# Cross-attention and a two-round mixture of experts on eight cores: weight splits move to ScalarE and GpSimd, VectorE steps take PSUM operands, three products use native fp32, and loads and score tiles are reordered

### Which function is being tuned?

```python
# x: (1, 2048, 256); ctx_768: (1, 1601, 192)
q = layernorm(x) @ Wq + bq                      # 256 x 256
k = ctx @ Wk + bk; v = ctx @ Wv + bv            # 192 x 256
out = softmax(q @ k.T / sqrt(32)) @ v @ Wo + bo # one head over 256 columns
x = x + tanh(g_xattn) * out
xf = layernorm(x)
for j in range(2):                              # two rounds over the same weights
    gate = xf @ router_W[j] + router_b[j]
    sel = top 2 of 6 of (gate + gate_bias[j])
    weights = softmax(where(sel, gate, -inf))
    h = xf @ exp_Wup[e] + exp_bup[e]            # six experts e, all for every token
    h = silu(h @ exp_Wg[e] + exp_bg[e]) * h
    combined = sum over e of weights[e] * (h @ exp_Wdown[e] + exp_bdown[e])
    s = (xf @ share_Wup + share_bup).reshape(-1, 2, 256)
    s = silu(s @ share_Wg + share_bg) * s
    y = xf + combined + (s @ share_Wdown + share_bdown).sum(axis=1)
    xf = y * rsqrt(mean(y * y) + 1e-6) * norm_w[j]
x = x + tanh(g_ffn) * xf
```

### What was edited?

- Weights of the feed-forward part: GpSimd makes all 22 low parts and VectorE none. Both lists follow one order, that in which TensorE uses the matrices (`SPLIT_ORDER`); six come before the second layer norm.
- VectorE steps with PSUM operands: the attention output with its residual stays in PSUM (`attended`) for the statistics and the norm, and ScalarE copies it to `x2` afterwards; the router's intermediate values lie partly in PSUM; two of the small steps of `inverse` become tensor_scalar.
- q, z and Wv Wo are one float32 matmul a chunk, with no split of `wa`; Wv Wo moves from ahead of z to behind the value transposes of tile 0.
- Context: VectorE makes both low parts of the transposed context, GpSimd the first block's high part and both halves of `yn`'s low part.
- Loads: x in one load with two tokens a partition, then Wq, the context and Wk by use; the columns load from ScalarE's queue. The transposed context lies block by block.
- Scores of the two tiles are interleaved (`SCORE_ORDER`). The matmuls at the start that use no data (`WARM_START`) go from 20 to 26.

```diff
+SPLIT_ORDER = [(0, 0), (1, 0), (0, 1), (1, 1), (1, 2), (2, 0), (3, 0), (2, 1), (0, 2), (4, 0), (3, 1), (1, 3),
+               (5, 0), (4, 1), (2, 2), (6, 0), (5, 1), (3, 2), (6, 1), (4, 2), (5, 2), (6, 2)]
+BEFORE_NORM = 6
...
-LN_BANKS, Q_BANKS, Z_BANKS, VO_BANK = (0, 3), (1, 2), (0, 3, 1), 7
+LN_BANKS, Q_BANKS, Z_BANKS, VO_BANK = (0, 3), (1, 2), (0, 3, 1), 6
 SCORE = ((4, 5, 6, 7), (0, 1, 2, 3))
+SCORE_ORDER = [(0, 0), (0, 1), (0, 2), (1, 0), (0, 3), (1, 1), (1, 2), (1, 3)]
...
-WARM_START, WARM_GAP, WARM_NORM = 20, 3, 16
+WARM_START, WARM_GAP, WARM_NORM = 26, 3, 16
...
+        wa = sb("wa", [P, WA])
...
+        xn_t = sb("xn_t", [P, C, TOK])
+        q32 = sb("q32", [P, C, TOK])
...
+        def router_part(first, square=False):
+            n = TILES * NE * (NE if square else 1)
+            part = ps[:, R_BANK, TOK + first:TOK + first + n]
+            if square:
+                return part.rearrange("p (t a b) -> p t a b", t=TILES, a=NE)
+            return part.rearrange("p (t a) -> p t a", t=TILES)
+
+        g_ps, b_ps = (router_part(TILES * NE * i) for i in range(2))
+        gt_ps, eq_ps = (router_part(TILES * NE * (2 + NE * i), True) for i in range(2))
+        c_ps = router_part(TILES * NE * (2 + 2 * NE))
+
+
...
+        def attended(t):
+
+            return ps[:, OUT_BANK[t], TOK:TOK + D]
...
-            for t in range(TILES):
-                sp.dma_start(x_in[:, t, :], x[t * P:t * P + P, :]).then_inc(ld_x[t], 16)
-            sp.dma_start(wa_raw[:, ATT_PARTS[0]], w_att[:, ATT_PARTS[0]]).then_inc(ld_wa[0], 16)
-            sp.dma_start(colp[:], cols).then_inc(ld_cols, 16)
-            for n in (2, 3, 1):
-                sp.dma_start(wa_raw[:, ATT_PARTS[n]], w_att[:, ATT_PARTS[n]]).then_inc(ld_wa[n], 16)
+            sp.dma_start(x_in[:], x.rearrange("(p t) d -> p t d", t=TILES)).then_inc(ld_x, 16)
+            def attention_weights(n):
+                sp.dma_start(wa[:, ATT_PARTS[n]], w_att[:, ATT_PARTS[n]]).then_inc(ld_wa[n], 16)
+
+            def context_block(b):
+                lo, hi = SB[b]
+                sp.dma_start(y_raw[:, 2 * lo:2 * hi], ctxT[:, 2 * lo:2 * hi]).then_inc(ld_y[b], 16)
+
+            attention_weights(0)
+            context_block(0)
+            attention_weights(1)
+            context_block(1)
+            context_block(2)
+            context_block(3)
+            for h in range(2):
+                sp.dma_start(yn_half(yn_raw[:, :, LO, :], h), yn_half(ctx, h)).then_inc(ld_yn[h], 16)
+            attention_weights(2)
+            attention_weights(3)
             sp.wait_ge(zeroed, 3)
             sp.dma_start(bo_rows[ONE_HI:ONE_HI + 1, D:C * D], b_o).then_inc(ld_bo, 16)
-            for b, (lo, hi) in enumerate(SB):
-                sp.dma_start(y_raw[:, :, lo:hi], ctxT[:, :, lo:hi]).then_inc(ld_y[b], 16)
...
+            lo, hi = SB[0]
+            pool.wait_ge(ld_y[0], 16)
+            nc.gpsimd.tensor_copy(yk[:, Y:YB + 1, lo:hi], raw_block(0)).then_inc(y_hi[0], 1)
...
+            for h in range(2):
+                pool.wait_ge(yn_split_hi, h + 1)
+                nc.gpsimd.tensor_tensor(yn_half(yn[:, :, LO, :], h), yn_half(yn_raw[:, :, LO, :], h), f(yn_half(yn[:, :, HI, :], h)),
+                                        ALU.subtract).then_inc(yn_split_lo, 1)
...
-            for m in range(WMATS[0]):
-                set_low(0, m)
-            set_low(2, 0)
+            for s, m in SPLIT_ORDER[:BEFORE_NORM]:
+                set_low(s, m)
             for t in range(TILES):
                 ln_root(1, t)
             pool.wait_ge(u_mm, TILES)
             nc.gpsimd.memset(acc[:, :, D:D + 1], float(np.sqrt(D * RMS_EPS))).then_inc(eps_done, 1)
-            set_low(2, 1)
-            set_low(2, 2)
-            for s in range(3, WSETS):
-                for m in range(WMATS[s]):
-                    set_low(s, m)
...
-            weights_high(0)
-            weights_high(2)
-            weights_high(3)
-            for c in range(C):
-                act.wait_ge(lnT_mm, c + 1)
-                nc.scalar.copy(xT_hi[:, c, :], ps[:, LN_BANKS[c], 0:TOK]).then_inc(lnT_hi, 1)
-            weights_high(1)
+            nc.scalar.dma_start(colp[:], cols).then_inc(ld_cols, 16)
+            act.wait_ge(lnT_mm, 1)
+            nc.scalar.copy(xn_t[:, 0, :], ps[:, LN_BANKS[0], 0:TOK]).then_inc(lnT_act, 1)
+            context_high(1)
             act.wait_ge(ld_cols, 16)
-            for c in range(C):
-                act.wait_ge(q_mm, c + 1)
-                nc.scalar.activation(q_hi[:, c, :], ps[:, Q_BANKS[c], 0:TOK], ACT.Identity,
-                                     bias=colp[:, BQ + c:BQ + c + 1]).then_inc(q_act, 1)
-            context_high(0)
-            context_high(1)
-            for part in (A, B, E):
+            act.wait_ge(q_mm, 1)
+            nc.scalar.activation(q32[:, 0, :], ps[:, Q_BANKS[0], 0:TOK], ACT.Identity, bias=colp[:, BQ:BQ + 1]).then_inc(q_act, 1)
+
+            def keys_high(part):
                 act.wait_ge(z_mm, part + 1)
                 nc.scalar.copy(zt[:, part, :], ps[:, Z_BANKS[part], 0:TOK]).then_inc(z_act, 1)
+
+            keys_high(A)
             context_high(2)
+            keys_high(B)
+            keys_high(E)
             context_high(3)
             rows_high(0)
-            rows_high(1)
             act.wait_ge(ld_rows, 16)
...
-            order = [(1, 0), (0, 0), (1, 1), (0, 1), (1, 2), (0, 2), (1, 3)]
-            order += [(s, m) for s in range(2, WSETS) for m in range(WMATS[s])]
+            def sets_high(first, end):
+                for s, m in SPLIT_ORDER[first:end]:
+                    set_high(s, m)
             exponent(0)
-            act.wait_ge(wvo_sum, 1)
-            nc.scalar.copy(wvo_hi[:], vo[:].rearrange("p (c n) -> p c n", c=C)).then_inc(wvo_act, 1)
+            rows_high(1)
             for i in range(4):
                 probs_high(0, i)
             exponent(1)
-
-            act.wait_ge(half_done, 1)
-            nc.scalar.activation(warm[:], half[:], ACT.Silu)
+            sets_high(0, 2)
             probs_high(1, 0)
             probs_high(1, 1)
             values_high(0)
             probs_high(1, 2)
             probs_high(1, 3)
-            for s, m in order[0:7]:
-                set_high(s, m)
+            act.wait_ge(wvo_sum, 1)
+            nc.scalar.copy(wvo_hi[:], ps[:, VO_BANK, :].rearrange("p (c n) -> p c n", c=C)).then_inc(wvo_act, 1)
+            sets_high(2, 3)
+
+            act.wait_ge(half_done, 1)
+            nc.scalar.activation(warm[:], half[:], ACT.Silu)
+            sets_high(3, 5)
             values_high(1)
-            for s, m in order[7:13]:
-                set_high(s, m)
+            sets_high(5, 11)
             def input_high(r, t):
                 act.wait_ge(xT_mm, TILES * r + t + 1)
                 nc.scalar.copy(xT_hi[:, :, t * P:t * P + P], turned(t)).then_inc(xs_act, 1)
+
+            def keep_attended(t):
+
+                act.wait_ge(xs_dve, TILES)
...
-            LATER = [18, 18, 19, 21, 21, 22, 22, 22, 22]
+            LATER = [14, 15, 17, 18, 19, 20, 21, 22, 22]
...
+                nc.vector.tensor_tensor(yk[:, Y_LO, lo:hi], raw_block(b)[:, 0], f(yk[:, Y, lo:hi]), ALU.subtract).then_inc(y_lo, 1)
+                nc.vector.tensor_tensor(yk[0:DR, YE, lo:hi], raw_block(b)[0:DR, 1], f(yk[0:DR, YB, lo:hi]),
+                                        ALU.subtract).then_inc(ye_lo, 1)
...
-            weights_low(0)
-            weights_low(2)
-            for c in range(C):
-                dve.wait_ge(lnT_hi, c + 1)
-                nc.vector.tensor_tensor(xT_lo[:, c, :], ps[:, LN_BANKS[c], 0:TOK], f(xT_hi[:, c, :]),
-                                        ALU.subtract).then_inc(lnT_lo, 1)
-            weights_low(1)
+            dve.wait_ge(lnT_mm, C)
+            nc.vector.tensor_copy(xn_t[:, 1, :], ps[:, LN_BANKS[1], 0:TOK]).then_inc(lnT_dve, 1)
+            dve.wait_ge(one_rows, 1)
+            context_low(0)
             dve.wait_ge(ld_cols, 16)
-            for c in range(C):
-                dve.wait_ge(q_act, c + 1)
-                nc.vector.scalar_tensor_tensor(out=q_lo[:, c, :], in0=ps[:, Q_BANKS[c], 0:TOK],
-                                               scalar=colp[:, BQ + c:BQ + c + 1], in1=f(q_hi[:, c, :]),
-                                               op0=ALU.add, op1=ALU.subtract).then_inc(q_dve, 1)
-
-            dve.wait_ge(wvo_mm, 1)
-            dve.wait_ge(ld_bo, 16)
-            nc.vector.tensor_tensor(vo[:], ps[:, VO_BANK, :], bo_rows[:], ALU.add).then_inc(wvo_sum, 1)
-            context_low(0)
-            dve.wait_ge(z_act, 1)
-            nc.vector.tensor_tensor(zt[:, A_LO, :], ps[:, Z_BANKS[A], 0:TOK], f(zt[:, A, :]), ALU.subtract).then_inc(z_dve, 1)
-            for part, rows_ in ((B, slice(DR, P)), (E, slice(ONE_LO, ONE_LO + 1))):
+            dve.wait_ge(q_mm, C)
+            nc.vector.tensor_scalar(q32[:, 1, :], ps[:, Q_BANKS[1], 0:TOK], colp[:, BQ + 1:BQ + 2], None, ALU.add).then_inc(q_dve, 1)
+            context_low(1)
+
```

(170 more changed lines are left out.)

98 lines of the change are left out of this document (27 added, 71 removed).

### What did one profiled run look like?

One profiled execution on the slowest core, in us unless ns is written; L12 is line 12 of the kernel. 1 busy time (PEld: TensorE's weight loads), 2 busy tenths in 40 slices (PEclk: granted clock), 3 DMA queues, 4 the chain that ended last, 5 costly groups with the idle time before them and its releaser, 6 DMA issues.

```text
span 127.9 us, 2343 instructions; the slowest of 8 cores (126.2 to 127.9 us)
## 1 busy us (share of the span) xinstructions
PE 113.0 (88%) x828; PEld 108.7 (85%) x828; DVE 98.6 (77%) x220; ACT 72.9 (57%) x158; POOL 45.0 (35%) x58
## 2 busy tenths in 40 slices
PE   6938998979999598919999999999999999999950
PEld 6838976969989498819999999997999999999940
DVE  0745699996877699999669976895288799687893
ACT  4045686769899357404776665524256757455530
POOL 7504637950089999952170040023000000000211
PEclk9996899999999959996899999999999999999998
DMA  4899998889992000000000000000000000000002
GB/s 94 168 256 311 281 342 198 260 149 344 379 416 90 0 0 0 0 0 0 5 0 0 0 5 0 0 0 3 0 5 0 0 0 5 0 3 0 0 0 82
DMA packets 5573, 10.86 MB, mean 85 GB/s; under 512 B 805, under 2 KB 4026, under 8 KB 5434
## 3 DMA queue, kind: packets, MB, share of 16 engines
q1 hardware_dynamic: 5562, 10.72, 28.4%
HBM read 10.45 MB, written 0.26 MB: 84 GB/s over the span
## 4 chain that ended last, share of the span: by engine, by line
PE 60%; DVE 16%; ACT 6%; POOL 5%; DMA 5%; issue 3%; SPq 2%; POOLq 1%; DVEq 0%; ACTq 0%
PE ps L941 48%; DMA wa_raw<-w_att 5%; POOL w_lo L421 4%; PE ps L1019 3%; DVE yk L632 3%; DVE w_lo L636 3%; PE ps L1054 2%; ACT pT_hi L507 2%; PE ps L1041 2%; PE ps L964 1%; DVE h_lo L783 1%; DVE state L731 1%; PE ps L1058 1%; PE ps L1088 1%; DVE rt_b L830 1%
## 5 line engine op out<-in xcount | busy, mean ns | idle before, releaser
L421 POOL TENSOR_TENSOR w_lo<-w_raw,w_hi 128x512 fp32r<-128x512 f32 x18 | 24.6, 1395 | 21.7 <-ACT w_hi L468 21.7
L783 DVE SCALAR_TENSOR_TENSOR h_lo<-ps,colp,h_hi 128x256 fp32r<-128x256 f32 x32 | 14.0, 478 | 9.4 <-ACT h_hi L546 9.3
L554 ACT ACTIVATE sg<-ps,colp 128x256 f32<-128x256 f32 x32 | 13.4, 472 | 11.6 <-PE ps L941 11.5
L546 ACT ACTIVATE h_hi<-ps,colp 128x256 fp32r<-128x256 f32 x32 | 13.5, 473 | 10.8 <-PE ps L941 10.8
L941 PE MATMUL ps<-xT_hi,w_hi 128*128 128x256 f32 x64 | 18.2, 304 | 0.4 <-ACT xT_hi L539 0.3
L941 PE MATMUL ps<-xT_hi,w_lo 128*128 128x256 f32 x64 | 17.9, 299 | 0.0
L941 PE MATMUL ps<-h_hi,w_hi 128*128 128x256 f32 x64 | 17.0, 288 | 0.0
L941 PE MATMUL ps<-h_hi,w_lo 128*128 128x256 f32 x64 | 16.8, 284 | 0.0
L941 PE MATMUL ps<-h_lo,w_hi 128*128 128x256 f32 x64 | 13.0, 284 | 3.6 <-DVE h_lo L783 3.6
L445 POOL TENSOR_TENSOR a_lo<-aa,a_hi 128x256 fp32r<-128x256 f32 x2 | 1.5, 742 | 41.5 <-ACT a_hi L565 41.5
L941 PE MATMUL ps<-w_hi,a_hi 128*128 128x256 f32 x56 | 14.5, 280 | 0.0
(11 more groups left out here) (157 smaller groups left out, 270.5 us busy)
## 6 DMA issues: line engine op xcount, KB each, us to landing
w_raw<-w_ffn SPq DMA_DIRECT2D x6, 768.0 KB, 12.5
y_raw<-ctxT SPq DMA_DIRECT2D x3, 400.0 KB, 7.9
w_raw<-w_ffn SPq DMA_DIRECT2D x1, 1024.0 KB, 6.9
wa_raw<-w_att SPq DMA_DIRECT2D x3, 256.0 KB, 5.5
yn_raw<-ctx SPq DMA_DIRECT2D x1, 672.0 KB, 10.8
yn_raw<-ctx SPq DMA_DIRECT2D x1, 576.0 KB, 11.2
y_raw<-ctxT SPq DMA_DIRECT2D x1, 402.0 KB, 9.1
wa_raw<-w_att SPq DMA_DIRECT2D x1, 384.0 KB, 6.5
```

The source lines that it names most:

```text
L421: nc.gpsimd.tensor_tensor(w_lo[s][:, mat(m)], w_raw[s][:, mat(m)], f(w_hi[s][:, mat(m)]), ALU.subtract).then_inc(w_split_lo[s], 1)
L546: nc.scalar.activation(h_hi[:, n % 2, c, :], ps[:, H_BANKS[n % 3], c * TOK:c * TOK + TOK], ACT.Identity, bias=colp[:, BU + C * k + c:BU + ...
L554: nc.scalar.activation(sg[:, n % 2, c, :], ps[:, G_BANKS[n % 2], c * TOK:c * TOK + TOK], ACT.Silu, bias=colp[:, BG + C * k + c:BG + C * k ...
L783: nc.vector.scalar_tensor_tensor(out=h_lo[:, n % 2, c, :], in0=ps[:, H_BANKS[n % 3], c * TOK:c * TOK + TOK], scalar=colp[:, BU + C * k + c ...
```

### What were the times without the change?

| | before |
|---|---|
| time, median of 2 runs | 131.63 us (131.1 to 132.16) |
| the profiled execution | 129.94 us, span 127.9 us on the slowest core |
| spans of the 8 cores | 126.2 to 127.9 us |
| busy: TensorE, VectorE, ScalarE, GpSimd | 113.0, 98.6, 72.9, 45.0 us |
| chain that ended last | PE 60%, DVE 16%, ACT 6%, POOL 5%, DMA 5% |
| TensorE busy, 40 to 45, 45 to 50, 50 to 55, 55 to 60 us | 3.59, 5.00, 3.66, 2.77 us |
| granted clock, 10 to 15 and 45 to 50 us | 0.66 and 0.69 |
| bytes moved by DMA | 10.86 MB, nearly all before 40 us |

### Did it help?

The edit saved 6.1% of the run time.

| | before | changed |
|---|---|---|
| time, median | 131.72 us (10 runs, 130.71 to 132.32) | 123.81 us (11 runs, 122.83 to 124.68) |
| ratio, 95% interval | | 0.9393 (0.9348 to 0.9439) |
| the profiled execution; its span on the slowest core | 129.94; 127.9 us | 124.12; 122.3 us |
| spans of the 8 cores | 126.2 to 127.9 us | 119.1 to 122.3 us |

The change takes 7.9 us off the median. The two profiled executions are 5.8 us apart, and the traces can speak for these 5.8 only: the profiled execution of the kernel before was 1.8 us under that kernel's median.

A forecast was written before the change was run, and what follows sets the result against it. TensorE was taken to wait for other engines where the change acts first, and later to set the pace itself. Round one 8 + attention 1.5 + layer norm 1 = 10.5 us off 131.6, so 121 us, range 117 to 126.

The forecast's parts named there:

- VectorE's splits and the routing steps hold TensorE up in the first feed-forward round: First feed-forward round: three weight splits before the first h_lo, then slow routing steps, cost 11 us over the second round.
- The 8 us of round one: First feed-forward round: without splits on VectorE and with routing operands in PSUM, it takes about 32.5 us, 8 us less.
- 1.5 for a low clock: First feed-forward round: about 1.5 us of the gain given back for a low granted clock when the round begins.
- 1 for a_lo and the shared sum: First feed-forward round: 1 us of the gain given back because these two steps still have both operands in SBUF.
- GpSimd keeps ahead of TensorE with all 22 splits: Feed-forward weights: 22 splits take 30.4 us, six before the norm; sixteen take 22 us, one needed per about 1.4 us.
- The layer norm from PSUM, 1 us less: Layer norm after attention: reading its input from PSUM takes 1 us off.
- Wv Wo among the value products, 1.8 us given back: Attention: four native fp32 matmuls, at least 0.22 us each, allowed twice that, cost 1.8 us.
- The attention part, 1.5 us less: Attention: scores some 4 us earlier, first transposes 3 us earlier, 1.8 us given back for Wv Wo; net 1.5 us.

### Why was the prediction right, and where its terms missed?

**The main cause: round one runs without a gap.** The forecast was that VectorE's splits and the routing steps hold TensorE up in the first feed-forward round, and that both go away. They do: over the eight cores the round takes 33.94 us (33.93 to 33.94) instead of 39.55, and nothing outside it is shorter on balance, since its first product starts at 44.96 us before and 45.00 us after, and what follows takes 42.05 and 42.06 us on core 0. With the router's values put back in SBUF alone the kernel took 128.2 us and not 123.8, with four weight splits put back on VectorE alone 126.8 us.

The 5.6 us are not all waiting. TensorE's two waits in round one on core 0 of the kernel before, and then the whole round and 3.2 us of it (busy us of PE, PEld, DVE, ACT, POOL; then granted clock, DMA share, GB/s):

```profile
50.80 0.57 PE L941 MATMUL ps<-h_lo,w_hi 128*128 128x256 f32 x2 [1.91 <-DVE h_lo L783]
57.09 0.51 PE L941 MATMUL ps<-h_lo,w_hi 128*128 128x256 f32 x2 [1.67 <-DVE h_lo L783]
```

```profile
44.61:84.15 39.54, 35.96 (x287) 35.56 (x288) 35.55 (x72) 22.35 (x51) 17.36 (x14) 0.96 0.00 1
51.00:54.20 3.20, 3.20 (x17) 3.20 (x17) 3.13 (x4) 0.84 (x2) 3.20 (x4) 0.51 0.00 0
```

Both waits are for h_lo, the low part that VectorE makes of a unit's up product: the first stands behind VectorE's three weight splits, the second behind the routing steps. TensorE idles 3.6 us in all. After the first wait the granted clock falls to the lower level for some 3.2 us, in which one matmul follows another by 0.21 us and not 0.118; by these figures that costs about 1.4 us, an estimate. About 0.6 us are left over. Five cores look like this one. On cores 1 and 6 the clock was low from the round's start (0.63 and 0.56 up to 50 us), TensorE idled 2.3 us only, and the round took as long, 39.6 us. In the changed kernel the clock is 1.00 and the idle time nothing in the round, on all eight cores.

**Why the routing steps were slow.** They waited for GpSimd. Two of the steps, each in both rounds of the kernel before (engine, operation, count, then shortest, median and longest ns):

```profile
L834 DVE TENSOR_TENSOR rt_eq<-rt_b x2: 228/765/1302, 53.7 to 93.5; 128x72 f32<-128x72 f32 x2
L835 DVE TENSOR_TENSOR rt_eq<-rt_eq,tri x2: 238/711/1184, 55.1 to 93.7; 128x72 f32<-128x72 f32 x2
```

In round one, beside GpSimd's back-to-back splits, the first takes 1302 ns; in round two, when GpSimd has none, 228. A step that takes 0.23 us alone lasts about as long as one of GpSimd's splits there (1.38 us): 1.07 us of it is waiting. And in the changed kernel with the router, the splits and the norm put back, three such steps that fell into a 2 us pause of GpSimd took 0.23 us each, and the next one, once it worked again, 1.08 us. One operand in PSUM frees them: in the changed kernel they take 0.23 us each in the midst of 13.8 us of splits, and with the router's values back in SBUF they took 0.90 to 1.32 us again. The Trainium skill, page "SBUF — State Buffer", section "SBUF: two separate sides", says that GpSimd shares a port pair with VectorE under an exclusive lock, that a VectorE operation with two SBUF inputs needs it against a GpSimd operation that reads SBUF, and that the loser waits for the whole instruction. By that rule a wait would last up to one split and a PSUM operand would end it; these traces agree: beside splits of 1.38 us the routing steps waited up to 1.14 us (1.31 us and not 0.17), and with a PSUM operand they did not wait.

**The 8 us of round one: right in kind, sized by two errors that partly cancel.** The forecast set round one against round two and read 11 us of waits on VectorE out of 40.8 against 29.8 us. The ends were not alike: round one was counted to the filler matmuls (on no data) after its last product, round two to its last gate product (109.14 + 9.94), beside which 36 down matmuls, 4.3 us at 0.118 us each, still run. Read to the same end a round takes 34.1 us, so only 6.7 us were there to gain on that core, and in 3.6 of them TensorE waited for VectorE; its clock stood at 0.50 from 45 to 48 us and at 0.60 from 58 to 60 us, which the forecast did not count into the old round. Then 2.5 us were given back, 1.5 for a low clock and 1 for a_lo and the shared sum, two VectorE steps that keep both operands in SBUF. Neither came: the granted clock was 1.00 from 46.29 us to the end of the round, and a_lo does take 1.11 us beside GpSimd and not 0.68, but TensorE never waits for it. Forecast 8 us off (8.5 by its own terms), measured 5.6 in the median over the cores and 7.1 between the two slowest cores.

**GpSimd keeps ahead of TensorE with all 22 splits: right.** It made six before the norm and eleven more by 58.5 us, and TensorE never waited for one in the round.

**The layer norm from PSUM, 1 us less: right.** From the first transpose of the normed state to the first up product it takes 1.47 us, 2.40 before (medians over the cores), 0.9 us less. With the norm's operands back in SBUF, together with the router and the four splits, it took 2.30 us, and with the splits alone put back 1.45.

**Wv Wo among the value products, 1.8 us given back: right.** This product of two weights now stands between the probabilities and the values; its four matmuls take 1.74 us of the chain.

**The attention part, 1.5 us less: wrong.** The scores were to start 4 us earlier and the first transposes 3, with 1.8 given back (which leaves 1.2, not 1.5). The scores start at 16.84 us in the median and started at 16.77, the exponent at 23.15 and 22.90. Two things were left out. First, ScalarE's step for q, which the products for z need, stands behind the cast of a context block that lands at 11.6 us on the slowest core; q's products end at 9.5, three filler matmuls at 9.8, TensorE idles, and z starts at 13.03 us. Second, the clock. The window of z on the slowest core (core 3) and on core 5 of the same execution (busy us of PE, PEld, DVE, ACT, POOL; then granted clock, DMA share, GB/s):

```profile
13.00:18.49 5.49, 5.46 (x13) 4.41 (x14) 2.50 (x6) 1.50 (x3) 0.00 (x0) 0.50 0.83 256
```

```profile
13.00:18.49 5.49, 5.48 (x27) 4.67 (x27) 4.16 (x9) 3.76 (x6) 0.86 (x1) 1.00 1.05 338
```

After 3.2 us of idle TensorE core 3 was granted 0.50, the lower level (1.2 GHz), and z took 5.46 us; core 5 idled 2.0 us, stayed at 1.00, and z took 2.83 us. That is most of the 3.2 us between the spans of these two cores (122.3 and 119.1 us). The second slowest core (122.1 us) has the same z of 5.46 us, the other five 4.2 to 4.5.

Moving the step for q ahead of that cast brought the scores 3.5 us forward and left the kernel at 124.6 us, because the exponent then stood behind tanh, which waited until 23.3 us for a 13 KB load far back in the queue. With this load moved up as well the exponent came at 20.67 us in the median, the first up product at 42.5 us and not 45.0, and the kernel took 121.4 us; with the load moved up alone it took 124.3 us. So 2.4 us were to be had in the attention part, and the order of ScalarE's list and of the loads kept them.

**What stays open.** The medians differ by 7.9 us and the profiled executions by 5.8; for the other 2 us there is no trace. In eight of nine other executions of the kernel before the slowest core's granted clock was 0.93 to 0.943, and 0.955 in the traced one, which points at the clock and does not show it.

With the router, the splits and the norm put back together the kernel took 129.0 us, against 130.8 for the kernel before on the same chip, and its round one 36.5 us and not 39.55. So putting the named causes back brings back 2.6 of the 5.6 us. Its trace says what is missing: the wait for the splits is there (1.9 us on each core), the second wait of 1.7 us behind the routing steps is not, and the clock stays at 1.00 on six cores. GpSimd pauses there during the routing steps, which it does not in the kernel before. That the new order of the splits makes this pause is argued, and was not tried alone; nor does a run show why the clock fell after a 1.9 us wait in the kernel before and not after one as long here.

### What carries over to other kernels?

A short VectorE step that takes several times what the same step takes elsewhere in the trace is waiting inside its own duration: compare the two, and look at what GpSimd does beside the slow one. Give such steps one PSUM operand, or put them where GpSimd rests; don't sum the gains of such cures, since what one step costs depends on what GpSimd does just then, and the clock may fall after a wait. To price a stage by its twin, count both to the same instruction. When an engine's list is reordered, ask of each item what load it waits for, since everything behind it waits too: two such waits side by side hide each other, and taking away one shows nothing.

### What was not expected of the hardware?

Whether of 12 or of 72 columns, a step with both operands in SBUF costs 0.9 to 1.3 us beside GpSimd's splits of 512 columns, so the wait is set by GpSimd's instruction and not by the step's size. A split of 512 columns on VectorE took 0.69 us with GpSimd idle (early in the kernel before, at 6.84 us) and up to 1.77 us beside GpSimd's splits.

Native fp32 matmuls of 256 columns took 0.435 us each at a granted clock of 1.00 (1.74 us for four) and 0.91 us at 0.50 (5.46 us for six). Three fp32r matmuls, at 0.118 us each at a clock of 1.00, take 0.35. So native fp32 saves the splits and not TensorE's time.
